# A fused transformer layer on one core: the last stages' loads issued inside the windowed attention, their scalings on ScalarE, additions on GpSimd, BF16 masks and another order of the feed-forward's splitting

## The chip, the cores and the metric

The kernel is one program on one core of a Trainium2 chip. A core has TensorE (PE, matrix products), VectorE (DVE), ScalarE (ACT), GpSimd (POOL) and SyncE (SP, which here issues DMA transfers). Each engine runs its own instructions in order and waits for the others by semaphores. The metric is the device time in microseconds (us) of one execution; the median of several is compared.

## What is computed

Three residual blocks follow one another on `x` of shape (16, 32, 512): 16 batches, 32 channels, 512 points.

```python
x = x + xattn(ctx_4096, layernorm(x), ...)      # two layers of windowed attention over sorted points, then a mix
x = x + attn(layernorm(x))
x = x + ffn(layernorm(x), ...)

# the end of xattn: three 32-channel maps are joined and mixed
h2 = lrelu(instance_norm(h2, (2, 3))); feats2 = h2.max(axis=-1)
h3 = einsum('oc,bcn->bon', W_conv3, concatenate([feats, feats1, feats2], axis=1))
return lrelu(instance_norm(h3, (2,)))

# attn: for each of the 512 points, attention over the 16 batches
q = transpose(x, (2, 0, 1))                     # (512, 16, 32)
prob = softmax(einsum('lnc,lmc->lnm', q, q) / sqrt(32)); msg = einsum('lnm,lmc->lnc', prob, q)
return x + transpose(msg, (1, 2, 0))

# ffn: down(silu(gate(x)) * up(x)), 512 -> 1792 -> 512, the weights integers times a scale for each row
```

## The kernel before

The program is a row of blocks that end in a barrier of all engines. In a block each engine has its list of instructions, written out by hand in the order in which it runs; no scheduler changes it. The blocks are: `sort_and_prepare`, then for each of two layers `gather_windows` and `window_attention`, after the first layer `close_layer`, after the second `finish_on_chip`, and at last `feed_forward`. The change touches the last three stages.

`window_attention` (layer 1) runs through 88 units of 24 points in each of four strips. GpSimd takes the differences of neighbours and centre from the big tile `sorted_rows` (L933, up to three units ahead); SP copies them to where the matmuls need them (`by_head`, L955, and three of four copies of `twice`, L834, called from `double_heads`); ScalarE issues the fourth copy. After the last unit's difference nothing reads `sorted_rows`. TensorE runs a loop over the units, the last two of them written out behind the loop. SP's last issues are the `twice` copies of the last two units.

`finish_on_chip` does, in this order:
- SP loads the mixing weights `w_mix` (2 DMAs, L1483) and the first 64 feature rows into `first`, which lies in `sorted_rows` (8 DMAs of 256 KB, L1487). ScalarE's queue loads the input rows `x_rows` into the tile `room` (4 DMAs, L1575).
- TensorE waits for `w_mix`, turns it and multiplies two averaging matrices (L1501, L1503); only then comes its averaging of the statistics that VectorE has joined (L1505 and L1507). ScalarE copies the turned weights and loads the table of the square root. VectorE has the rest of the statistics in a chain of small steps; the inverse deviation goes by `Newton` (L99 to L105: VectorE, a square root on ScalarE at L94, VectorE again).
- VectorE scales the maxima `hmax` (16 instructions of 256 columns, L1636) and bends them (`bend`, 8 of 512 columns, L1632). TensorE multiplies `first` (L1513) and `hmax` (L1519) by the mixing weights into `products`.
- VectorE takes statistics of `products` (`take_stats`, L1646 and L1649), joins them over the quarters (`join_quarters`, L1656 to L1659, `Newton`), scales `products` into `x1` (16 of 128 columns, L1670), and for each of four quarters bends `x1` (L1676), adds `x_rows` (L1677) and takes statistics again. A second `join_quarters` follows, and the scaling of `x1` into `queries` (16 of 128 columns, L1681).
- ScalarE copies `queries` into `stage` (`make_stage`, L1589). Four steps of attention follow. In a step `score` turns the stage on TensorE (L1533), lays a mask into `banks` (four FP32 matmuls of `ident` by `apart`, L1541) and adds the scores (L1549); VectorE takes maximum and difference (`take_top`), ScalarE the exponential, VectorE sum, division and transposition; `weigh` is TensorE's product with the values (L1560); `take_said` adds the message to `base` on VectorE (L1702). TensorE does `score(i + 1)` ahead of `weigh(i)`. GpSimd adds `x1` and `queries` into `base` (L1494).

`feed_forward` takes statistics once more and scales `x2_quarters` into `normed` on VectorE (16 of 128 columns, L1876). TensorE turns four tiles of it (L1797). For each tile t the turned values are split into three BF16 parts: ScalarE writes the high part (L1825), VectorE the rest (L1882), ScalarE the middle part (L1828), VectorE the low part (L1887). ScalarE's order before is high(0), middle(0), high(1), middle(1) and so on. After the fourth low part the 336 matmuls of gate and up begin (L1806), then the 168 of down (L1814).

## Time and profile before

| | us |
|---|---|
| median of three runs | 1431.87 (1431.85 to 1435.78) |
| the profiled execution: its time | 1427.92 |
| its span in the profile | 1426.0 |
| windowed attention's end to the last stage's start | about 1193.8 |
| start of the gate and up matmuls | 1311.2 |

The span is what the profile covers; 1.9 us lie around it. All times below count from the span's start. TensorE is busy 79% of the span, VectorE 72%, ScalarE 51%, GpSimd 53%, but the two main loops and the feed-forward's matmuls make up nearly all of that. The stretch from 1193.8 to 1311.2 has other limits, and it is there that nearly all edits lie.

### The profile page before, as it was taken

The page shows a single profiled execution, that of the slowest core. Times are in us where ns is not written, and L with a number is a line of the kernel's source. Part 1 is how long each engine was busy: PE and PEld are TensorE (multiplying, and loading weights), DVE is VectorE, ACT ScalarE, POOL GpSimd, SP SyncE. Part 2 cuts the span into 40 slices and gives each one's busy share as a digit, 9 for nine tenths or more (in the row PEclk, how much of TensorE's full clock was granted, in tenths as well). Part 3 has the DMA queues.
Part 4 walks back from the last instruction along what each step waited for, and adds up shares of the span by engine and source line. Part 5 has one row for each costly group of instructions (what it writes and reads, how often), then busy time and mean ns, then how long its engine had stood idle before and what let it go on. Part 6 is the DMA issues. An engine that isn't in the chain of part 4 may idle for free. (4 is left out here: it accounts for less than half of the span.)

```text
span 1426.0 us, 112351 instructions
## 1 busy us (share of the span) xinstructions
PE 1133.5 (79%) x51039; PEld 821.1 (58%) x51050; DVE 1030.5 (72%) x2629; ACT 720.3 (51%) x1417; POOL 749.5 (53%) x619
## 2 busy tenths in 40 slices
PE   3410397999999999679689999999999995164998
PEld 3300134676666766523478888888888883052443
DVE  7999596999999999868456666666666664845341
ACT  5620034666666666423467777777777772022330
POOL 4020014999999999411457777777676760010120
PEclk9755699999999999979799999999999997556999
DMA  7410462223222232266355555555555554002001
GB/s 224 152 30 4 104 144 52 72 73 77 70 72 72 74 76 60 50 150 129 79 127 144 142 143 143 144 144 141 145 144 145 137 136 91 0 3 60 1 1 30
DMA packets 95845, 135.03 MB, mean 95 GB/s; under 512 B 19741, under 2 KB 88953, under 8 KB 95737
## 3 DMA queue, kind: packets, MB, share of 16 engines
q1 hardware_dynamic: 83160, 109.70, 31.2%
q10 hardware_dynamic: 10048, 13.06, 4.3%
q0 software_dynamic: 2528, 11.01, 2.3%
q8 instruction: 45, 0.74, 0.2%
q14 instruction: 64, 0.52, 0.1%
HBM read 42.67 MB, written 4.26 MB: 33 GB/s over the span
## 5 line engine op out<-in xcount | busy, mean ns | idle before, releaser
L987 POOL TENSOR_TENSOR probs<-exps,point_inv 128x480 f32<-128x480 f32 x352 | 358.8, 1040 | 172.1 <-DVE point_inv L1238 162.2
L933 POOL TENSOR_TENSOR shared<-sorted_rows,centre 128x960 f16<-128x960 f32 x170 | 322.5, 1897 | 0.3
L1011 ACT ACTIVATE room<-ps_mapped 128x512 f32<-128x512 f32 x352 | 205.8, 595 | 77.2 <-PE ps_mapped L1124 77.1
L1156 PE MATMUL outs<-probsT,room 128*32 128x30 f32 x16896 | 227.2, 198 | 11.5 <-issue 10.5
L1018 ACT ACTIVATE probsT<-ps_probsT 128x512 f32<-128x512 f32 x352 | 189.7, 589 | 64.0 <-PE ps_probsT L1134 63.8
L1156 PEld LDWEIGHTS outs<-probsT,room 128*32 128x32 f32 x16896 | 196.8, 110 | 36.4 <-issue 28.9
L1134 PE MATMUL ps_probsT<-ident,probs 128*128 128x128 f32 x1408 | 191.3, 279 | 28.5 <-issue 25.7
L1225 DVE TENSOR_REDUCE row_max<-scores 128x32 f32<-128x320 f32 x176 | 84.6, 480 | 170.2 <-PE scores L1102 170.2
L1102 PE MATMUL scores<-by_head,apart_points 128*30 128x40 f16 x16896 | 184.3, 186 | 13.5 <-issue 7.4
L1102 PEld LDWEIGHTS scores<-by_head,apart_points 128*30 128x30 f16 x16896 | 161.6, 92 | 40.6 <-ACT apart_points L1049 18.9
L1134 PEld LDWEIGHTS ps_probsT<-ident,probs 128*128 128x128 f32 x1408 | 152.9, 142 | 41.1 <-issue 31.9
L1035 ACT ACTIVATE exps<-shifted 128x320 f32<-128x320 f32 x176 | 82.9, 471 | 152.3 <-DVE shifted L1227 152.3
L1124 PE MATMUL ps_mapped<-w_near,twice 128*30 128x64 f16 x11264 | 153.8, 195 | 3.7 <-issue 2.8
L727 PE MATMUL products<-hot,room 128*32 128x512 bf16 x1536 | 93.0, 394 | 54.3 <-DVE hot L669 54.1
L1124 PEld LDWEIGHTS ps_mapped<-w_near,twice 128*30 128x30 f16 x11264 | 118.0, 95 | 23.7 <-issue 18.9
L1219 DVE STREAM_TRANSPOSE room<-ps_mapped 128x512 f32<-128x512 f32 x176 | 123.9, 704 | 0.2 <-issue 0.2
L669 DVE TENSOR_SCALAR hot<-ordered,point 128x2048 bf16<-128x2048 f16 x120 | 87.0, 791 | 28.7 <-DMA ordered<-orders_scratch 20.7
L727 PEld LDWEIGHTS products<-hot,room 128*32 128x32 bf16 x1536 | 40.1, 100 | 114.5 <-issue 60.3
L1248 DVE BATCH_NORM_STATS2 hstats<-outs 128x6 f32<-128x240 f32 (+1 forms) x264 | 94.0, 384 | 11.6 <-PE outs L1156 11.6
L1115 PE MATMUL ps_mapped<-apart_points,w_wide 128*128 128x480 f16 x352 | 95.0, 391 | 0.5 <-DVE room L1219 0.5
L1227 DVE TENSOR_TENSOR shifted<-scores,row_max 128x320 f32<-128x320 f32 x176 | 86.5, 492 | 6.0
L1249 DVE TENSOR_REDUCE hmax<-outs 128x24 f32<-128x240 f32 (+3 forms) x176 | 87.5, 497 | 0.0
(327 smaller groups left out, 1401.2 us busy)
## 6 DMA issues: line engine op xcount, KB each, us to landing
by_head<-shared SPq DMA_DIRECT2D x704, 60.0 KB, 4.9
twice<-shared SPq DMA_DIRECT2D x258, 120.0 KB
ordered<-orders_scratch SPq DMA_DIRECT2D x30, 512.0 KB, 8.5
twice<-shared ACTq DMA_DIRECT2D x94, 120.0 KB, 2.6
centre<-feats_scratch SPq DMA_DIRECT2D x64, 128.0 KB
sorted_rows<-in_L_ffn_down_wq POOLq DMA_DIRECT2D x4, 896.0 KB, 4.8
sorted_rows<-in_L_ffn_gate_wq POOLq DMA_DIRECT2D x4, 768.0 KB, 6.0
sorted_rows<-in_L_ffn_up_wq POOLq DMA_DIRECT2D x4, 768.0 KB, 5.2
```

The lines of the kernel that those rows point to most:

```text
L727: ins = nc.tensor.matmul(products[32 * place:32 * place + 32, b % 2, :], by_point[:, s, c, b, :], hot[:, b % 2, c, perm[place], :], start= ...
L933: ins = eng.tensor_tensor(vectors[:, n % VSLOTS].rearrange("p (s c j) -> p s c j", s=STRIPS, j=WIN), unit_rows(sorted_rows, n), unit_centr ...
L987: gp.tensor_tensor(probs[:, n % 2, groups, 0:BLK].rearrange("p b (q j) -> p b q j", q=TRI), exps[:, n % 2, groups].unsqueeze(2).broadcast_ ...
L1011: sc.activation(mapped[:, n % 2, k * PER_MAP:(k + 1) * PER_MAP, :], ps_mapped[k % 2][:].rearrange("p (b o) -> p b o", o=O), ACT.Copy).then ...
L1018: sc.activation(probsT[:, n % 2, bank], ps_probsT[bank][:], ACT.Copy).then_inc(probsT_ready, 1)
L1102: ins = mm(out.rearrange("p (h j) -> p h j", h=HEADS), apart[:, at:at + BLK], by_head[:, slot, :, point * WIN:(point + 1) * WIN], start=(q ...
L1115: ins = mm(there.rearrange("p e (q j) -> p e q j", q=TRI), g["w_wide"][:, part, :], points, start=(part == 0), stop=(part == 1), skip_grou ...
L1124: ins = mm(ps_mapped[k % 2][32 * h:32 * h + BLK, i * O:(i + 1) * O], twice[:, slot, h // 2, points], w_near[:, h, :], start=True, stop=Tru ...
L1134: ins = nc.tensor.transpose(ps_probsT[bank][:, i, :], probs[:, slot, group * HEADS:(group + 1) * HEADS, :] .rearrange("p h c -> p (h c)"), ...
L1156: ins = mm(outs[slot][go * O + oh * C:go * O + (oh + 1) * C, gh * DATA + e * BLK:gh * DATA + (e + 1) * BLK], mapped[:, slot, strip * SUBS ...
L1219: vec.transpose(mapped[:, n % 2, k * PER_MAP:(k + 1) * PER_MAP, :].rearrange("p b o -> p (b o)"), ps_mapped[k][:]).then_inc(mapped_ready, 1)
L1248: vec.bn_stats(hstats[:, pair, gh, u, :], outs[n % 2][:, gh * DATA:gh * DATA + points * WIN])
```

## The change

- **Loads.** `finish_on_chip` no longer loads. A new function `load_tail` issues the same 14 DMAs on SP's queue at the end of `window_attention` of layer 1, behind a wait for the last difference. All three tiles now lie in `sorted_rows` (`tail_tiles`). TensorE waits once for all of `first`, ahead of the first product, and does its averaging of the joined statistics ahead of the work on `w_mix`.
- **Scalings.** The 16 scalings of `hmax`, the 16 of `x1` and 7 of the 16 of `queries` are ScalarE activations, `scale * x + bias` with both taken from a tile, a value for each partition; VectorE makes the bias in one small instruction ahead of each set (`away_scaled`, `q_away`). In the feed-forward ScalarE scales tiles 1 and 3 of `normed`, VectorE tiles 0 and 2.
- **Additions.** The four additions of `x_rows` are GpSimd's. VectorE bends quarter t+1 ahead of the statistics of quarter t.
- **First stage.** `stage` 0 is copied by VectorE, stages 1 to 3 by ScalarE as before.
- **Masks.** GpSimd casts `ident` and `apart` to BF16 at the block's start, and the four mask matmuls of each `score` take these.
- **Splitting.** In the feed-forward ScalarE's order is high(0), high(1), middle(0), high(2), middle(1), high(3), middle(2), middle(3).

```diff
+def load_tail(engine, g, sorted_rows):
+    first, w_mix, x_rows = tail_tiles(sorted_rows)
+    for copy in range(2):
+        engine.dma_start(w_mix[:, :, copy, :], g["w_mix"].rearrange("o (k f) -> o k f", k=2)).then_inc(g["w_mix_in"], 16)
+    for t in range(RT):
+        some = g["feats"][0:64, t * BPT:(t + 1) * BPT, :]
+        for half in range(2):
+            engine.dma_start(first[64 * half:64 * half + 64, t * BPT:(t + 1) * BPT, :],
+                             some[:, :, half * STRIP:(half + 1) * STRIP]).then_inc(g["first_in"], 16)
+    for quarter in range(4):
+        engine.dma_start(x_rows[quarter * C:(quarter + 1) * C],
+                         g["x"][:, :, quarter * P:(quarter + 1) * P].rearrange("b c l -> c b l")).then_inc(g["x_in"], 16)
...
+            if layer == 1:
+                sp.wait_ge(vectors_ready, NUNITS)
+                load_tail(sp, g, sorted_rows)
...
         def _(pool):
-            pool.wait_ge(queries_ready, 1)
+            nc.gpsimd.tensor_copy(one_hot[:], g["ident"][:])
+            nc.gpsimd.tensor_copy(mask[:], g["apart"][:]).then_inc(mask_ready, 1)
+            pool.wait_ge(g["x_in"], 64)
+            for t in range(FOUR):
+                pool.wait_ge(x_bent, t + 1)
+                nc.gpsimd.tensor_tensor(of_four(x1, t), of_four(x_rows, t), of_four(x1, t), ALU.add).then_inc(x_added, 1)
+            pool.wait_ge(queries_ready, 2)
...
-                    mm(banks[:, quarter, 0:ITS * 32], g["ident"][:], g["apart"][:], start=True, stop=False,
+                    mm(banks[:, quarter, 0:ITS * 32], one_hot[:], mask[:], start=True, stop=False,
...
+            act.wait_ge(shift_ready, 1)
+            for pair in range(PAIRS):
+                for gh in range(GH):
+                    ins = sc.activation(hmax[:, pair, gh], hmax[:, pair, gh], ACT.Identity,
+                                        bias=away_scaled[:, pair, gh:gh + 1], scale=rstd[:, pair, gh:gh + 1])
+                ins.then_inc(normed_ready, 1)
             q_newton.on_scalar(act, eps_ready, 2, 2)
+            mixed = products[:].rearrange("p t (b l) -> p (t b) l", b=4)
+            act.wait_ge(q_ready, 1)
+            for t in range(FOUR):
+                for b in range(4 * t, 4 * t + 4):
+                    ins = sc.activation(x1[:, b, :], mixed[:, b, :], ACT.Identity, bias=q_away[:, 0, b:b + 1],
+                                        scale=q_rstd[:, b:b + 1])
+                ins.then_inc(fused_ready, 1)
...
+            for b in range(ON_VECTOR, B):
+                ins = sc.activation(queries[:, b, :], x1[:, b, :], ACT.Identity, bias=q_away[:, 1, b:b + 1],
+                                    scale=q_rstd[:, b:b + 1])
...
+            bend_mixed(0)
             for t in range(FOUR):
+                if t + 1 < FOUR:
+                    bend_mixed(t + 1)
+                dve.wait_ge(x_added, t + 1)
                 ins = take_stats(x1, t)
             join_quarters(1, ins)
-            for b in range(B):
+            for b in range(ON_VECTOR):
...
+            act.wait_ge(away_ready, 1)
+            normalise(1)
+            normalise(3)
+            high_part(0)
+            for t in range(1, RT):
+                high_part(t)
+                middle_part(t - 1)
+            middle_part(RT - 1)
```

SP's list, before, from the last copies of the windowed attention to the last load of `finish_on_chip` (branches, `L81` and `L74` are block ends and barriers):

```order
L834 DMA twice<-shared 64x960 x6
L864 UNCONDITIONAL_BRANCH
L75 UNCONDITIONAL_BRANCH
L81 ISA
L74 UNCONDITIONAL_BRANCH
L1480 UNCONDITIONAL_BRANCH
L1483 DMA w_mix<-in_L_xattn_W_conv 32x2x64 x2
L1487 DMA sorted_rows<-feats_scratch 64x4x256 x8
```

The same place on SP in the changed kernel:

```order
L857 DMA twice<-shared 64x960 x6
L837 DMA sorted_rows<-in_L_xattn_W_conv 32x2x64 x2
L841 DMA sorted_rows<-feats_scratch 64x4x256 x8
L844 DMA sorted_rows<-in_x 32x16x128 x4
L887 UNCONDITIONAL_BRANCH
```

All 14 loads stand ahead of the barrier now, behind the last `twice` copies in the same queue.

VectorE's list, before, at the scaling, bending, adding and statistics of `x1` (the tile is printed as `x`):

```order
L105 TENSOR_TENSOR q_rstd<-q_rstd,q_work 128x16
L1670 TENSOR_SCALAR x<-mix_products,q_mean,q_rstd 128x128 x16
L1676 SCALAR_TENSOR_TENSOR x<-x 128x512
L1677 TENSOR_TENSOR x<-room,x 128x512
L1646 BN_STATS quarter_parts<-x 128x6 x4
L1649 BN_AGGR quarter_stats<-quarter_parts 128x2 x4
```

The same place on VectorE in the changed kernel:

```order
L105 TENSOR_TENSOR q_rstd<-q_rstd,q_work 128x16
L1700 SCALAR_TENSOR_TENSOR q_away<-q_mean,q_rstd 128x16
L1710 SCALAR_TENSOR_TENSOR x<-x 128x512 x2
L1684 BN_STATS quarter_parts<-x 128x6 x4
L1687 BN_AGGR quarter_stats<-quarter_parts 128x2 x4
L1710 SCALAR_TENSOR_TENSOR x<-x 128x512
```

The 16 scalings have gone to ScalarE and the additions to GpSimd; two bends stand ahead of the first statistics.

ScalarE's list in the changed kernel at the start of the feed-forward, where before it held only the square root and then L1825 and L1828 in turn:

```order
L94 ACTIVATE ff_work<-ff_work 128x16
L1871 ACTIVATE ff_normed<-shared,ff_away,ff_rstd 128x128 x8
L1877 ACTIVATE normedT<-ff_banks 128x4x128 x2
L1882 ACTIVATE normedT<-normed_rest 128x4x128
L1877 ACTIVATE normedT<-ff_banks 128x4x128
L1882 ACTIVATE normedT<-normed_rest 128x4x128
```

Eight scalings stand ahead of the first high part, and two high parts ahead of the first middle part.

## Rows read from the trace of the kernel before

**Rows 1.** Stages: us, busy (instructions) by engine, granted TensorE clock, DMA share, GB/s.

```profile
1193.80:1203.80 10.00, 2.00 (x8) 1.72 (x9) 2.90 (x13) 1.95 (x5) 0.00 (x0) 0.50 1.01 192
1203.80:1219.20 15.40, 9.62 (x64) 1.64 (x64) 15.13 (x59) 0.00 (x0) 0.00 (x0) 0.83 0.41 83
...
1222.90:1238.70 15.80, 0.00 (x0) 0.00 (x0) 15.32 (x57) 0.00 (x0) 0.00 (x0) 0.50 0.00 0
...
1242.40:1247.80 5.40, 0.00 (x0) 0.00 (x0) 4.21 (x17) 1.12 (x2) 1.08 (x1) 0.50 0.01 2
...
1298.90:1311.20 12.30, 3.78 (x16) 2.74 (x18) 9.36 (x25) 5.74 (x9) 0.00 (x0) 0.64 0.39 84
1311.20:1421.00 109.80, 109.27 (x493) 49.44 (x502) 34.88 (x48) 25.82 (x43) 16.19 (x14) 0.99 0.03 8
```

**Rows 2.** Timeline, attention's end to Newton: start, us, engine, instruction, [idle before, releaser].

```profile
1168.40 6.58 SPq L834 DMA_DIRECT2D twice<-shared  x6
...
1199.02 0.29 PEld L1501 LDWEIGHTS mix_misc<-ident,w_mix 32*128 32x128 f32 x2 [6.92 <-DMA w_mix<-in_L_xattn_W_conv]
...
1200.44 0.29 DVE L1619 TENSOR_SCALAR shift<-mix_sums,b_scaled 128x16 f32<-128x16 f32 x1 [5.79 <-PE mix_sums L1505]
...
1200.67 1.28 ACT L94 ACT_TABLE_LOAD   x1
...
1202.69 0.21 ACT L94 ACTIVATE norm_work<-norm_work 128x16 f32<-128x16 f32 x1 [0.73 <-DVE norm_work L99]
```

**Rows 3.** Groups of ScalarE by form: count, busy us, mean ns, idle before.

```profile
L1841 ACT ACTIVATE sig<-ff_banks,ff_scales 128x512 f32<-128x512 f32 x14 | 9.6, 687 | 35.7 <-PE ff_banks L1806 35.7
...
L1344 ACT ACTIVATE room<-turned 128x256 bf16<-128x256 f32 x8 | 2.6, 381 | 6.3 <-PE turned L1334 6.3
...
L1596 ACT ACTIVATE values<-attn_turned 128x512 f32<-128x512 f32 x4 | 2.4, 588 | 1.0 <-PE attn_turned L1533 1.0
...
L766 ACT ACTIVATE to_heads<-ident 128x128 f32<-128x128 f32 x2 | 0.6, 310 | 32.2 <-PEq L74 32.2
...
L1580 ACT ACTIVATE average<-mix_misc 128x128 f32<-128x128 f32 x1 | 0.3, 283 | 0.0
```

**Rows 4.** Groups of VectorE by form, 1190 to 1311.

```profile
L1702 DVE TENSOR_TENSOR shared<-mix_products,room 128x128 f32<-128x128 f32 x16 | 4.8, 371 | 4.0 <-PE mix_products L1560 4.0
...
L1681 DVE TENSOR_SCALAR queries<-x,q_mean,q_rstd 128x128 f32<-128x128 f32 x16 | 4.2, 338 | 0.0
```

**Rows 5.** Group of GpSimd by form, whole span.

```profile
L1494 POOL TENSOR_TENSOR room<-x,queries 128x512 f32<-128x512 f32 x4 | 5.0, 1276 | 65.2 <-DVE queries L1681 65.2
```

**Rows 6.** Timeline of the quarters of `x1` on VectorE: one of four, and the next.

```profile
1229.52 0.87 DVE L1646 BATCH_NORM_STATS2 quarter_parts<-x 128x6 f32<-128x128 f32 x4
1230.42 0.38 DVE L1649 BATCH_NORM_AGGREGATE quarter_stats<-quarter_parts 128x2 f32<-128x6 f32 x4
1230.72 0.66 DVE L1676 SCALAR_TENSOR_TENSOR x<-x 128x512 f32<-128x512 f32 x1
```

**Rows 7.** Timeline of TensorE at the windowed attention's end and in the attention over batches.

```profile
1185.97 0.26 PE L1156 MATMUL outs<-probsT,room 128*32 128x30 f32 x5 [2.44 <-issue]
...
1248.72 1.92 PE L1541 MATMUL mix_products<-apart,ident 128*128 128x128 f32 x8
...
1268.37 0.35 PE L1560 MATMUL mix_products<-attnT,values 32*32 32x32 f32 x12 [1.96 <-issue]
...
1279.30 0.40 PE L1560 MATMUL mix_products<-attnT,values 32*32 32x32 f32 x26 [2.56 <-issue]
```

**Rows 8.** DMA queues from 1265 to 1269: packets, MB, share of 16 engines.

```profile
q8 instruction: 1, 0.02, 1.5%
```

**Rows 9.** DMA queues from 1205 to 1210, while the loads run.

```profile
q1 hardware_dynamic: 1020, 0.98, 96.9%
q8 instruction: 1, 0.02, 1.9%
```

**Rows 10.** Chain that ended last, in the feed-forward's splitting.

```profile
1303.77 0.63 ACT normedT L1828
```

More of the change, by code:

```diff
@@ L1434, in finish_on_chip @@
         rstd, work = sb("norm_rstd", [P, PAIRS, GH]), sb("norm_work", [P, 3, PAIRS, GH])
-        first = sorted_rows[:, 0:B * STRIP].rearrange("p (b n) -> p b n", b=B)
-        w_mix, w_first, w_last = sb("w_mix", [C, 2, 2, 64]), sb("w_first", [P, C]), sb("w_last", [P, C])
+        first, w_mix, x_rows = tail_tiles(sorted_rows)
+        w_first, w_last = sb("w_first", [P, C]), sb("w_last", [P, C])
         average = g["average4"]
-        x_rows, base = (g["room"][:, i * B * QL:(i + 1) * B * QL].rearrange("p (b l) -> p b l", b=B) for i in range(2))
+        away_scaled, q_away = sb("away_scaled", [P, PAIRS, GH]), sb("q_away", [P, 2, B])
+        one_hot, mask = (ctx.enter_context(nc.sbuf_tensor(name, [P, P], BF16)) for name in ("one_hot", "mask_half"))
+        base = g["room"][:, 0:B * QL].rearrange("p (b l) -> p b l", b=B)
         x1, queries = sb("x1", [P, B, QL]), sb("queries", [P, B, QL])
@@ L1452, in finish_on_chip @@
         turned = ctx.enter_context(nc.psum_tensor("attn_turned", [P, ITS, P], F32))
-        w_in, x_in = sem("w_in"), sem("x_in")
-        first_in = [sem(f"first_in{t}") for t in range(FOUR)]
         w_turned, w_ready = sem("w_turned"), sem("mix_w_ready")
@@ L1478, in of_four @@
             return tile[:, 4 * t:4 * t + 4, :].rearrange("p b l -> p (b l)")
-        @block.sync
-        def _(sp):
-            for copy in range(2):
-                sp.dma_start(w_mix[:, :, copy, :], g["w_mix"].rearrange("o (k f) -> o k f", k=2)).then_inc(w_in, 16)
-            for t in range(FOUR):
-                some = g["feats"][0:64, t * BPT:(t + 1) * BPT, :]
-                for half in range(2):
-                    sp.dma_start(first[64 * half:64 * half + 64, t * BPT:(t + 1) * BPT, :],
-                                 some[:, :, half * STRIP:(half + 1) * STRIP]).then_inc(first_in[t], 16)
         @block.gpsimd
         def _(pool):
-            pool.wait_ge(queries_ready, 1)
+            nc.gpsimd.tensor_copy(one_hot[:], g["ident"][:])
[5 more added lines that the diff above has]
+            pool.wait_ge(queries_ready, 2)
             for t in range(FOUR):
@@ L1573, in _ @@
             sc = nc.scalar
-            for quarter in range(4):
-                act.dma_start(x_rows[quarter * C:(quarter + 1) * C],
-                              g["x"][:, :, quarter * QL:(quarter + 1) * QL].rearrange("b c l -> c b l")).then_inc(x_in, 16)
             act.wait_ge(w_turned, 1)
@@ L1683, in _ @@
             ins.then_inc(queries_ready, 1)
+            dve.wait_ge(queries_ready, 2)
+            whole = queries[:]
+            vec.tensor_copy(stage[:, 0], bass.AP(whole.tensor, whole.offset, [whole.ap[0], [1, SPAN], [QL, B]]))\
+                .then_inc(first_stage_ready, 1)
             flat = "p q r c -> p (q r) c"
@@ L1821, in _, with normalise, high_part @@
             newton.on_scalar(act, eps_ready, 1, 1)
-            for t in range(RT):
+            def normalise(t):
+                for b in range(4 * t, 4 * t + 4):
+                    ins = nc.scalar.activation(normed[:, b, :], x2_quarters[:, b, :], ACT.Identity,
+                                               bias=away_scaled[:, b:b + 1], scale=rstd[:, b:b + 1])
+                ins.then_inc(odd_normed, 1)
+            def high_part(t):
                 act.wait_ge(turned_ready, t + 1)
@@ L1873, in _ @@
             newton.on_vector(dve, link, banks[:, 5, 0:B], rstd[:], eps_ready, 1)
-            for t in range(RT):
+            vec.scalar_tensor_tensor(away_scaled[:], mean[:], -1.0, rstd[:], ALU.mult, ALU.mult).then_inc(away_ready, 1)
+            for t in range(0, RT, 2):
                 for b in range(4 * t, 4 * t + 4):
```

61 lines of the change are left out of this document (35 added, 26 removed).

## The prediction, made before the change was timed

> **What bounds the kernel now.** I read the stages first [rows 1]. The change touches only 1193.8 to 1311.2, and there no engine is the bound for long: they take turns. From 1193.8 to 1203.8 the DMA engines are the busy ones (share 1.01, 192 GB/s) and VectorE works 2.90 of 10.0 us. From 1203.8 to 1238.7 VectorE is nearly full (15.13 of 15.40, then 15.32 of 15.80) while ScalarE and GpSimd stand still (0.00 and 0.00). From 1242.4 to 1247.8 VectorE scales `queries` and ScalarE then copies the stage. In the feed-forward's head, 1298.9 to 1311.2, VectorE has 9.36 of 12.3 and ScalarE 5.74, in turn. Then TensorE is full to the end (109.27 of 109.8). So each us taken from this stretch is a us of the kernel, as long as its successor is not held by something else. The timeline of the start shows the first wait: TensorE's work on `w_mix` begins at 1199.02, 6.92 idle, released by the DMA, and VectorE's `shift` at 1200.44 has waited 5.79 for the averaging behind it [rows 2].
>
> **The sum is made against the profiled execution, 1427.92.** The three timed runs lie above it by 3.9 to 7.9, so I subtract the same gain from their median, 1431.87.
>
> **Loads, 4.5 gained.** VectorE had waited 5.79 when `shift` began at 1200.44 [rows 2]; the averaging and its semaphores need 0.7 of that. In the changed list the averaging comes first on TensorE, so `shift` stands at 1195.35: 5.1 sooner. Behind it come the turning of `w_mix` and the product of the averages, 1.15, then three copies on ScalarE, 0.5, and the table load, 1.28 [rows 2]. That ends at 1198.15. The square root, at 1202.69 before, would now be wanted at 1197.6. It comes 0.55 late: 5.1 - 0.55 = 4.5. If the table load had room, 5.1; if the first work on cold code is slower, 3.9. Are the loads there in time? SP issues its last `twice` copies from 1168.40 for 6.58 [rows 2], so the 14 loads start at 1175. They are 3.1 MB; at 192 GB/s [rows 1] that is 16 us, to about 1192, ahead of 1195.2. `x_rows`, last in the queue, is needed 30 us later. The `twice` copies stand ahead in the same queue, and their data is not wanted before 1179.6. SP has nothing else to do before the barrier.
>
> **Scaling of `hmax`, 1.1 gained.** Of the stage of 15.4 [rows 1] 0.5 are the last Newton steps and 4 x 1.2 the statistics behind [rows 6]: 16 scalings and 8 bends take VectorE 10.1. Now ScalarE scales and VectorE bends behind it, so ScalarE sets the pace. Its price isn't in the trace: no activation there has both scale and bias from a tile. The nearest rows: 256 columns from PSUM with constants, 381 ns; at 512 columns a scale from a tile costs 687 against 588 with constants, 0.1 more [rows 3]. With 0.1 for each of two operands, an SBUF source (310 against 283 at 128 columns [rows 3]) and 0.1 of overlap of neighbours it is 0.59 long and 0.49 apart; with 0.1 for both together 0.39 apart. I take 0.49, since a second operand is a second read. 0.25 for the new bias instruction (its like take 0.2 to 0.25), 15 x 0.49 + 0.59 = 7.9, and the last bend 0.7 [rows 6]: 8.9 to 9.0 against 10.1. Ends: 0.2 and 2.7. The last four products on TensorE end behind the first statistics either way.
>
> The Trainium skill (ScalarE: Activation LUTs, What ACT_TABLE_LOAD costs) puts each pointer operand at about 93 ns, with 186 ns + 0.833 ns a column below it. It speaks against this edit: by it the pace is 0.49 and the gain 1.1, where a price of one operand for both would give 2.7. The trace has only the single scale, 99 ns, which agrees as far as it goes.
>
> **Scaling and adding of `x1`, 5.4 gained.** Before: 15.8 from 1222.9 [rows 1]. Now ScalarE scales 128 columns from PSUM, 283 + 2 x 100 = 0.48 long, 0.38 apart [rows 3]; a quarter is ready each 1.53 from 1.86 on (bias 0.22 and a start of 0.04 included). VectorE bends it (0.66), GpSimd adds in 1.28 [rows 5], and VectorE takes statistics, whose start-to-start with what follows is 1.20 (1229.52 to 1230.72 [rows 6]). In order: bend 0 ends 2.6; add 0 ends 3.9; bend 1 3.4 to 4.1; statistics 0 to 5.3; bend 2 to 6.0; statistics 1 to 7.1; bend 3 to 7.8 (its quarter is ready at 6.4); add 3 to 9.1; statistics 3 to 10.4. 15.8 - 10.4 = 5.4. With 0.28 apart VectorE is the bound and it is 6.0.
>
> **`queries` and first stage, 1.5 gained.** Before 5.4 [rows 1]: 4.2 scalings (16 of 338 ns with 0.08 of overlap [rows 4]) and a copy of 1.04. Now bias 0.22, then the slower of 7 on ScalarE (6 x 0.39 + 0.49 = 2.8) and 9 on VectorE (2.4), then VectorE's strided copy of 512 columns. A strided addition of 128 takes 371 ns with overlap, 0.3 [rows 4], so 1.2 is the upper end; a plain 512-column pass is 0.66 [rows 6]. I take 0.8: 3.9. Ends: 1.0 and 2.2.
>
> **Masks, 2.2 gained.** Eight passes for four FP32 products take 1.92, at half the clock [rows 7]. Four BF16 products are at most four such passes, 0.96; I take 0.6, so each `score` is shorter by 1.3. In the first of four steps that is on the path. In the later ones TensorE meets waits of another kind: five times between 1258 and 1289 it stands for up to 2.56 with no releaser ("issue", two of them in [rows 7]), and each time one 16 KB packet of the instruction queue has gone shortly before (1.5% of 4 us x 16 engines = 0.96 long [rows 8]). So it runs out of code. Arriving sooner at such a point gains only what the request of the packet moves. I count 1.1 for the first step and a third of 1.3 for each of three others, 2.4, less 0.2 where the first `weigh` waits for VectorE anyway. Ends: 0.5 and 4.5. GpSimd's casts stand 50 us ahead of their use.
>
> **Feed-forward's head, 2.4 gained.** Before, 16 scalings (4.2), then the four tiles' parts in a chain of ScalarE and VectorE: 12.3 [rows 1], 11.9 without the start of the first matmul. Now bias 0.22; VectorE has tiles 0 and 2 at 2.3, ScalarE tiles 1 and 3 at 1.9 and 3.5 (8 at 0.39 apart). ScalarE's first high part thus waits for its own scalings, until 3.5, where before the first rest ran at 4.2. From there ScalarE alternates high and middle at 0.5 to 0.6 each [rows 3, 10] and VectorE rest and low at 0.6; with two high parts ahead neither waits long: rest 0 at 4.1, and eight VectorE passes with two gaps end at 9.4. 11.9 - 9.4 = 2.4. Ends: 1.7 and 3.2.
>
> **The new cost, 1.7 lost.** The loads now run beside the last two units of the windowed attention, which stand behind the loop in fresh code: TensorE waited 2.44 there at 1185.97 with no releaser [rows 7], and much the same once more. Three packets of code fall into 1176 to 1191. While the loads ran before, such a packet took 1.9% of 80 us = 1.52, and not 0.96 [rows 8, 9]: 0.56 more for each, 1.7. Nothing hides it: VectorE's last maxima wait for these products. If a packet also waits longer for its turn, up to 5; if it slips between, 0.3.
>
> Sum: 4.5 + 1.1 + 5.4 + 1.5 + 2.2 + 2.4 - 1.7 = 15.4. From 1427.92 that is 1412.5, from the median 1416.5.
>
> **The rivals.**
> - *ScalarE and GpSimd are slow helpers.* If GpSimd's addition and VectorE's bend can't run together and the activations are 0.1 longer still, `hmax` loses 0.5 and the two other sets give up 3.5 to 4.5: gain about 11, 1421. For it: no row has GpSimd's 512-column addition beside a bend; 1.28 was taken with VectorE idle [rows 5]. Against it: in the main loop both engines run side by side.
>  The Trainium skill (GPSIMD Engine Reference, Specifications) says that GpSimd's SBUF interfaces are shared with VectorE and that it contends with VectorE instructions that have two SBUF inputs. A bend is such an instruction. By that rule each of three overlaps of about 0.5 is added, 1.5 less gain; no row here decides it.
> - *Code starves beside the loads.* The three packets wait their turn in a full queue: 3 x 2.5 more, gain 8 to 9, 1423. Against it: only 0.56 more in [rows 9].
> - *All is cheaper.* Operands from tiles cost 0.1 together, and the requests for code move with the shorter masks: + 1.6 + 0.6 + 0.3 + 2.0, gain about 20, 1412.
> - *Slower.* The granted clock in the feed-forward is 0.99 over 109.8 us [rows 1] and 0.50 in much of the stretch before. TensorE now reaches the feed-forward after lighter work. At half clock each us of full-speed matmuls costs another. If the rise came later by more than 15.4 us of such work, the kernel would be slower; a stage wholly at 0.50 costs over 100. Against it: before, the rise came within 3 us of the first matmul.
> - *The loads don't come early.* If the wait for the last difference or the queue held SP until the barrier, the first term would go: 1421. The last difference is made by 1163, so I give it nothing of its own.
>
> **How the numbers follow.** Forecast 0.63, slow helpers 0.13, starving code 0.10, all cheaper 0.12, slower 0.02. The range 1410.0 to 1421.5 takes in the ends of the terms (not all on one side), the 1421 of the first rival, and most of the cheap case; it also allows for the 3.9 between profiled and median run. A change of 0.3%, 4.3 us, is about what a measurement of this kernel can tell from none. Faster by more: all cases but the slower one and the far end of starving code, 0.96; same 0.02; slower 0.02.
>
> **What would show it.** `shift` about 5 us earlier after the barrier, with no DMA wait, and a square root that waits for the table load; 16 activations on `hmax` 0.49 apart, those on `x1` 0.38 apart; 10.4 from Newton to the averaging where 15.8 stood; three or four waits of TensorE with no releaser still in the attention over batches; the head of the feed-forward 9.8 and not 12.3 long; the last two units of the windowed attention 1.7 longer. It is wrong above all if the activations with two operands from tiles are priced otherwise, or if the waits for code change.

## The result, and the profile after

The changed kernel takes 1424.39 us (median of five runs, 1421.96 to 1428.99) against 1431.87 before: ratio 0.9946, 95% interval 0.9929 to 0.9962. It is faster by 7.5, half of the 15.4 forecast, and its time lies outside the range of 1410.0 to 1421.5. The profiled execution took 1422.07, its span is 1419.9.

The sum of the prediction can be laid beside the trace stage by stage. A stage is the time from one instruction to the next that both kernels have. The first mark, VectorE's maxima of unit 85, stands ahead of all the waits that matter below.

| stage | before | after | gain | forecast |
|---|---|---|---|---|
| maxima of unit 85 to the last stage's first statistics | 13.89 | 21.69 | -7.80 | -1.7 |
| from there to the square root | 8.80 | 4.30 | 4.50 | 4.5 |
| to the first inverse deviation of `products` | 20.23 | 19.08 | 1.15 | 1.1 |
| to the averaging over `x1` | 15.80 | 10.92 | 4.88 | 5.4 |
| to the turning of stage 0 | 9.10 | 7.52 | 1.58 | 1.5 |
| attention over batches, to the feed-forward's statistics | 42.95 | 42.25 | 0.70 | 2.2 |
| feed-forward's statistics | 8.13 | 8.15 | -0.02 | 0 |
| feed-forward's head | 12.30 | 9.27 | 3.03 | 2.4 |
| sum | | | 8.0 | 15.4 |

The spans differ by 6.1, 1.9 less than this sum: 1.0 had already gone by the maxima of unit 85, 0.8 of it before the first load is issued, and 0.9 goes in the feed-forward's matmuls. Both are within chance: over all kernels run here the maxima of unit 85 come at 1177.1 to 1184.3, and the time from the first gate matmul to the end is 114.8 to 117.0. One row of the table is far off, the first.

Timeline of TensorE at the windowed attention's end, changed kernel: start, us, engine, line, instruction, in brackets the idle time before it and its releaser. The rows of before that answer to it are [rows 7].

```profile
1183.07 0.44 PE L1182 MATMUL outs<-probsT,room 128*32 128x30 f32 x27
1186.98 0.50 PE L1182 MATMUL outs<-probsT,room 128*32 128x30 f32 x35 [3.48 <-issue]
...
1194.01 0.32 PE L1182 MATMUL outs<-probsT,room 128*32 128x30 f32 x5 [5.54 <-issue]
1194.27 1.97 PE L1160 MATMUL ps_probsT<-ident,probs 128*128 128x128 f32 x8
1196.17 0.61 PE L1171 MATMUL outs<-centre_in,w_centre 128*64 128x240 f16 x4
1197.02 1.50 PE L1182 MATMUL outs<-probsT,room 128*32 128x30 f32 x109 [0.24 <-ACT probsT L1044]
1200.64 0.38 PE L1182 MATMUL outs<-probsT,room 128*32 128x30 f32 x19 [2.12 <-issue]
1203.50 0.61 PE L1524 MATMUL mix_sums<-pair_stats,average 128*128 128x16 f32 x2 [2.48 <-DVE pair_stats L1658]
```

The same place before:

```profile
1182.23 0.50 PE L1156 MATMUL outs<-probsT,room 128*32 128x30 f32 x35 [0.18 <-issue]
...
1186.16 1.09 PE L1134 MATMUL ps_probsT<-ident,probs 128*128 128x128 f32 x8
...
1191.70 0.53 PE L1156 MATMUL outs<-probsT,room 128*32 128x30 f32 x19 [1.92 <-issue]
```

Three waits without a releaser stand there in both kernels. They were 0.18, 2.44 and 1.92; they are 3.48, 5.54 and 2.12, together 6.6 longer. Counted over TensorE's matmuls and weight loads in their order, they stand exactly 256 instructions apart in both kernels, and TensorE goes on 2.6 to 2.9 us behind the start of a 16 KB packet on the instruction queue each time it stood for over 1 us. The eight turnings behind the second wait take 1.97 and not 1.09. The granted clock fell to 0.50 at about 1187.3 before and at about 1187.8 now; the turnings stood ahead of that fall and now stand behind it, as TensorE comes to them 8 us later. The windows show what ran beside: us, busy (instructions) of PE, PEld, DVE, ACT, POOL, clock, DMA share, GB/s.

```profile
1180.00:1188.00 8.00, 3.83 (x247) 3.21 (x250) 1.59 (x5) 2.93 (x7) 1.98 (x2) 0.99 1.11 234
1188.00:1194.00 6.00, 0.48 (x34) 0.34 (x25) 0.00 (x0) 0.59 (x2) 0.00 (x0) 0.50 0.93 164
```

In the second stretch hardly anything but the DMA engines works (TensorE 0.48 of 6.0). And the queues from 1184 to 1188 (packets, MB, share of 16 engines):

```profile
q1 hardware_dynamic: 1038, 0.91, 111.4%
q8 instruction: 1, 0.02, 2.1%
```

One code packet stands among 1038 packets of the loads. Its own transfer takes 2.1% of 4 us x 16 = 1.35. That is close to the 1.52 I had read [rows 9], and it explains none of the loss: what counts is when it starts. The starts of the single packets in the trace give it, with the maxima of unit 85 as the common mark:

| kernel | loads in flight | packet 1 after the mark | packet 1 to 2 | 2 to 3 | mark to last stage |
|---|---|---|---|---|---|
| before | none | -0.09 | 3.44 | 5.75 | 13.89 |
| changed | 3.1 MB, to 1194 | 3.11 | 7.22 | 6.72 | 21.69 |

Each of the first two packets starts 3 to 4 us late and TensorE, which runs in fresh code here, stands for it.

What the change was meant to do shows in these rows: VectorE's `shift`, the table load and square root on ScalarE, and its 16 scalings.

```profile
1202.68 0.77 DVE L1658 BATCH_NORM_AGGREGATE pair_stats<-hstats 128x2 f32<-128x66 f32 x2 [0.67 <-PEq L74]
1204.14 0.29 DVE L1661 TENSOR_SCALAR shift<-mix_sums,b_scaled 128x16 f32<-128x16 f32 x1 [0.70 <-PE mix_sums L1524]
...
1205.69 1.28 ACT L94 ACT_TABLE_LOAD   x1
1206.98 0.22 ACT L94 ACTIVATE norm_work<-norm_work 128x16 f32<-128x16 f32 x1
1208.84 7.98 ACT L1610 ACTIVATE hmax<-hmax,away_scaled,norm_rstd 128x256 f32<-128x256 f32 x16 [1.64 <-DVE away_scaled L1670]
```

`shift` stands 1.46 behind the first statistics and not 6.55 [rows 2], 5.1 sooner; the square root starts the moment the table is loaded; the scalings take 7.98 where 7.9 was forecast.

### The profile page after: what moved, and what is told of

Its sections match the earlier page's. It is cut to its first block and busy times, and to the rows that moved or that the text cites. A ratio compares the mean times of both kernels' runs of the same rounds, so it can differ in the third digit from the quotient of the medians.

```text
span 1419.9 us, 112338 instructions
## 1 busy us (share of the span) xinstructions
PE 1131.9 (80%) x51034; PEld 818.7 (58%) x51034; DVE 1016.0 (72%) x2583; ACT 738.7 (52%) x1463; POOL 754.8 (53%) x625
## 5 line engine op out<-in xcount | busy, mean ns | idle before, releaser
L727 PEld LDWEIGHTS products<-hot,room 128*32 128x32 bf16 x1536 | 40.2, 100 | 114.8 <-issue 60.2
```

Source lines behind the costliest of these rows:

```text
L727: ins = nc.tensor.matmul(products[32 * place:32 * place + 32, b % 2, :], by_point[:, s, c, b, :], hot[:, b % 2, c, perm[place], :], start= ...
```

## Experiments

Each kernel ran beside the kernel before on the same chip, whose median was 1430.91, 1428.21 and 1428.79 in the three sets; so ratios are compared and not times. A kernel for which a single execution is given is read by its trace alone. The edits are shown shortened, without the lines that only split a function or a semaphore. "Mark to last stage" is the column above.

**All loads behind the barrier again.**

```
 window_attention, sync:
-            if layer == 1:
-                sp.wait_ge(vectors_ready, NUNITS)
-                load_tail(sp, g, sorted_rows)
 finish_on_chip:
+        @block.sync
+        def _(sp):
+            load_mix(sp, g, sorted_rows)
+            load_first(sp, g, sorted_rows)
+            load_rows(sp, g, sorted_rows)
```

> The changed kernel with all 14 loads put back behind the barrier, on SyncE's queue in the same order; everything else is as changed. Theory (TensorE's code packets wait their turn among the loads): the two long waits with no releaser at the windowed attention's end, 3.48 and 5.54 us in the changed kernel, fall back to about 0.3 and 2.4, and the statistics of the last stage begin about 8.0 us earlier. Then w_mix lands 4 to 5 us behind the barrier again, the square root comes about 4.0 later against it, and the whole is 4 faster than the changed kernel: about 1420.4. Rival (the later end has another cause that moved along, the place of the code or chance from run to run): the attention's end stays as late, only the 4 are lost, about 1428.

1420.99, ratio 0.9940 (0.9919 to 0.9962).

```profile
1187.85 0.26 PE L1189 MATMUL outs<-probsT,room 128*32 128x30 f32 x5 [2.16 <-issue]
...
1194.18 0.38 PE L1189 MATMUL outs<-probsT,room 128*32 128x30 f32 x19 [2.19 <-issue]
```

The waits are 2.16 and 2.19, the first is gone, and mark to last stage is 13.91, that of the kernel before to 0.02. So it is the loads, not the other edits nor the place of the code. By stages the kernel gets 7.8 back and pays 1.35 at the square root (5.65 for 4.30) and 2.7 at the products behind, for which TensorE waits until all of `first` is there: 3.7 better, expected 4.0. The sum agrees, its parts don't: all 4.0 had been expected at the square root, but TensorE has `w_mix` 2.7 behind the last stage's first statistics, where the kernel before has it 5.1 behind them. The medians lie 2.4 further under their own kernel before than those of the changed kernel, but the ratios, 0.9940 and 0.9946, can't be told apart; the verdict rests on the trace.

**Only the 32 KB of `w_mix` early.**

```
 window_attention, sync:
-                load_tail(sp, g, sorted_rows)
+                load_mix(sp, g, sorted_rows)
 finish_on_chip:
+        @block.sync
+        def _(sp):
+            load_first(sp, g, sorted_rows)      # one semaphore for each quarter
+            load_rows(sp, g, sorted_rows)
```

> The changed kernel with only the two small loads of w_mix (32 KB together) issued in the windowed attention; the eight loads of first and the four of x_rows follow behind the barrier on SyncE's queue, first with a semaphore for each quarter. Theory: the 8.0 us of waits for code go, and w_mix is there in time, so the 4.5 of the loads stay: about 1416.4. first lands quarter by quarter until about 11 us behind the barrier; TensorE needs it for the statistics of products 16 us behind it, so nothing is lost; at most 1 us. Rival (the waits for code do not come from the loads): about 1424, or above it by what the later first costs.

1416.98, ratio 0.9903 (0.9876 to 0.9930). Mark to last stage is 13.37, the square root comes 4.30 behind it. Both gains are there together, the loads' 4.5 and a windowed attention that isn't held; it is 13.9 under its own kernel before, near the 15.4 that were forecast. The late `first` costs 1.04 (20.12 where the changed kernel has 19.08):

```profile
1195.00 0.38 PE L1192 MATMUL outs<-probsT,room 128*32 128x30 f32 x19 [2.23 <-issue]
1197.86 0.61 PE L1539 MATMUL mix_sums<-pair_stats,average 128*128 128x16 f32 x2 [2.48 <-DVE pair_stats L1673]
1202.05 1.93 PE L1552 MATMUL mix_products<-sorted_rows,w_first 64*32 64x512 f32 x8 [1.87 <-DMA sorted_rows<-feats_scratch]
1204.33 1.82 PE L1552 MATMUL mix_products<-sorted_rows,w_first 64*32 64x512 f32 x8 [0.35 <-DMA sorted_rows<-feats_scratch]
```

**The edit of the loads alone, on the kernel before.**

```
 window_attention, sync:
+            if layer == 1:
+                sp.wait_ge(vectors_ready, NUNITS)
+                load_tail(sp, g, sorted_rows)
 finish_on_chip, tensor:
-            pe.wait_ge(w_in, 32)
+            pe.wait_ge(aggregated, 1)
+            mm(of_batches[0], g["average"][layer][:], strip_stats[:, :, :, 0], start=True, stop=True).then_inc(mean_done, 1)
+            pe.wait_ge(g["w_mix_in"], 32)
```

> The kernel before with the edit of the loads alone: all 14 issued at the windowed attention's end, the averaging of the joined statistics first on TensorE. Theory: 8.0 lost in the attention's end, 4.5 gained behind the barrier: 3.5 slower than the kernel before, about 1435.4. Rival (my forecast's price of 1.7 for the loads beside the code): 2.8 faster, about 1429.

1431.53, ratio 1.0007 (0.9992 to 1.0021; ten executions).

```profile
1185.83 0.50 PE L1182 MATMUL outs<-probsT,room 128*32 128x30 f32 x35 [2.40 <-issue]
1193.96 0.32 PE L1182 MATMUL outs<-probsT,room 128*32 128x30 f32 x5 [6.83 <-issue]
```

The trace has both halves as expected: mark to last stage 22.15, 8.3 longer, the square root 4.31 and not 8.80 behind it. The times allow -1.1 to +3.0: the 2.8 gained by my price is excluded, the 3.5 lost lies just outside as well. Taken alone the edit was worth nothing.

**The four loads of `x_rows` behind the barrier,** `w_mix` and `first` (2.1 MB) early.

```
 window_attention, sync:
-                load_tail(sp, g, sorted_rows)
+                load_mix(sp, g, sorted_rows)
+                load_first(sp, g, sorted_rows)
 finish_on_chip, sync:
+            load_rows(sp, g, sorted_rows)
```

> The changed kernel with the four loads of x_rows (1 MB of 3.1) moved behind the barrier; w_mix and first stay in the windowed attention. Theory that a packet waits as long as transfers stand ahead of it: the queue is empty at about 1188 instead of 1193, so the first long wait (3.48) stays and the second (5.54) falls to about 2.4: some 4 faster, about 1420.4. Rival that each packet pays a fixed price beside loads: the second wait, which began at 1188.47, hardly changes, about 1424.

1419.88, ratio 0.9932 (0.9907 to 0.9957); the ratios can't tell it from the changed kernel, the trace can (mark to last stage 17.87 for 21.69). The waits are 2.13 and 2.63, so the second fell from 5.54 as expected; the transfers end at about 1188, and the second packet starts at 1187.63. The first wait, expected to stay at 3.48, is 2.13; it is 2.31 to 3.48 in the five kernels with more loads there, so 3.48 was a high draw.

**`x_rows` loaded twice.**

```
     for quarter in range(4):
         engine.dma_start(x_rows[quarter * C:(quarter + 1) * C], ...)
+    for quarter in range(4):
+        engine.dma_start(spare[quarter * C:(quarter + 1) * C], ...)
```

> The changed kernel with x_rows loaded twice in the windowed attention, the second copy into spare columns: 4.2 MB instead of 3.1, the same length of queue entries. Theory (the second packet of code comes only when the loads are through): the transfers last some 6 us longer, to about 1199 instead of 1193, and the second wait with no releaser grows from 5.54 to about 11. Rival (a packet has a fixed added wait of 3 to 4 us beside loads, however many stand behind): the second wait stays near 5.5 and the third, 2.12, grows to about 5, since loads now run beside it too.

A single execution, 1425.74. TensorE:

```profile
1189.02 0.58 PE L1186 MATMUL outs<-probsT,room 128*32 128x30 f32 x35 [2.31 <-issue]
...
1197.15 0.32 PE L1186 MATMUL outs<-probsT,room 128*32 128x30 f32 x5 [6.31 <-issue]
...
1203.78 0.53 PE L1186 MATMUL outs<-probsT,room 128*32 128x30 f32 x19 [1.92 <-issue]
```

My theory in its first form fell. Transfers last until about 1202, yet the second packet starts at 1194.36, in their midst, and the wait grows by 0.8 and not by 5.5. The rival wanted a third wait near 5; it is 1.92, but its packet starts at 1201.18, when all but the last few transfers are through, so this run doesn't decide it. A packet doesn't wait for the end of the loads; its delay is bounded.

**Never more than two large loads under way.**

```
+        if k >= 2:
+            engine.wait_ge(g["loaded"][k % 2], 16 * (k // 2))
         engine.dma_start(out, src).then_inc(g["loaded"][k % 2], 16)
```

> The changed kernel with its twelve large loads issued one by one, so that never more than two (512 KB, about 2.7 us of transfer) are under way. From one packet of code to the next TensorE took 3.44 us without loads, 7.2 to 8.3 beside a full queue, no matter how much stood behind it. If a packet waits behind what is already handed to the DMA engines, it is now later by at most 2.7: 4 to 6 from the first to the second packet. If any load beside it costs a fixed 4 us, 7.5 to 8. SyncE's issuing lasts longer and may hold the barrier, so the whole time says little.

A single execution.

```profile
1183.25 0.50 PE L1187 MATMUL outs<-probsT,room 128*32 128x30 f32 x35 [0.72 <-issue]
1187.26 0.32 PE L1187 MATMUL outs<-probsT,room 128*32 128x30 f32 x5 [2.71 <-issue]
...
1194.44 0.53 PE L1187 MATMUL outs<-probsT,room 128*32 128x30 f32 x19 [2.89 <-issue]
```

The first packet starts 0.17 after the mark and the second 4.53 after the first, inside the 4 to 6 of "it waits behind what is already handed over" and far from the 7.5 to 8 of a fixed price. The kernels together:

| kernel | packet 1 after the mark | packet 1 to 2 | mark to last stage |
|---|---|---|---|
| no loads beside (all behind the barrier; `w_mix` alone) | -0.22; 0.09 | 3.44; 3.44 | 13.91; 13.37 |
| two loads in flight | 0.17 | 4.53 | 16.93 |
| 2.1 MB, queue empty at 1188 | 2.07 | 4.73 | 17.87 |
| 3.1 MB | 3.11 | 7.22 | 21.69 |
| loads alone on the kernel before, 3.1 MB | 2.58 | 7.74 | 22.15 |
| 4.2 MB | 1.87 | 8.25 | 21.72 |

Packet 1 meets a full queue in all kernels with 2.1 MB or more and is 1.9 to 3.1 late there. For packet 2 the other kernels give the scatter: 3.38 to 4.14 in all seven without loads beside it, 7.22 to 8.25 in all five with a full queue (two more kernels with the changed kernel's loads have 7.38 and 8.21). So the delay follows the backlog only up to a full queue, 4 to 5 us a packet, and 4.2 MB are no worse than 3.1. Which buffer holds the packet back no run shows.

**All loads at the end of the attention, but behind the last packet of code.**

```
+                load_mix(sp, g, sorted_rows)
+                sp.wait_ge(probsT_ready, 2 * NUNITS + 2)
+                load_first(sp, g, sorted_rows)
+                load_rows(sp, g, sorted_rows)
```

> The changed kernel with w_mix loaded as early as there, and the loads of first and x_rows issued in the windowed attention too, but behind a wait for ScalarE's last copy of probabilities, which comes about 5 us ahead of the barrier's end, when the last packet of code is on its way. Theory (what counts is whether a packet stands behind transfers): the waits of TensorE stay at 0.2, 2.2 and 2.2, and first is there 5 to 6 us sooner than with the loads behind the barrier, which takes away the 1.0 that the products lost there: about 1 under that kernel, 1416. Rival (the last packet is caught by the new transfers): the third wait grows by 1 to 3 us, and the time is 1417 to 1419.

1418.51, ratio 0.9936 (0.9916 to 0.9955). The waits are as without loads (2.44, 2.19), the products lose nothing (19.08), and the kernel is still slower than expected for a reason I had left out:

```profile
1189.50 0.53 PE L1195 MATMUL outs<-probsT,room 128*32 128x30 f32 x19 [2.19 <-issue]
1197.41 0.61 PE L1537 MATMUL mix_sums<-pair_stats,average 128*128 128x16 f32 x2 [7.38 <-DVE pair_stats L1671]
```

7.38 where 2.48 stood. SyncE needs some 10 us to issue twelve loads, and the barrier waits for it. A transfer moved ahead of a barrier takes its issue time with it.

**The same for `first` alone, half on SyncE and half on ScalarE;** `w_mix` early, `x_rows` behind the barrier.

```
 window_attention, sync:
+                load_mix(sp, g, sorted_rows)
+                sp.wait_ge(probsT_ready, 2 * NUNITS + 2)
+                load_first(sp, g, sorted_rows, 0)
 window_attention, scalar:
+            if layer == 1:
+                act.wait_ge(probsT_ready, 2 * NUNITS + 2)
+                load_first(act, g, sorted_rows, 1)
```

> As the kernel with w_mix alone early, but first is issued at the end of the windowed attention, behind ScalarE's last copy of probabilities, half by SyncE and half by ScalarE; x_rows behind the barrier. In the run with all twelve loads at that place SyncE needed 11 us to issue them and so held the barrier: TensorE stood 7.4 us before the last stage where it stood 2.5 otherwise. Four issues on each of two queues take 2.6 us, less than the 3.5 that TensorE still works. Expected: waits for code 0.2, 2.2 and 2.2, 2.5 ahead of the averaging, the statistics of products 10.5 behind the square root (11.8 in the kernel with w_mix alone early): 1.0 under that kernel, 1416. Rival: the transfers catch the last packet of code, or the issues hold ScalarE at the barrier: 1418 to 1419.

1414.64, ratio 0.9901 (0.9885 to 0.9917, five executions): clearly ahead of the changed kernel's 0.9946. SyncE's and ScalarE's issues, and TensorE:

```profile
1189.05 3.38 SPq L845 DMA_DIRECT2D sorted_rows<-feats_scratch  x4
...
1189.06 4.32 ACTq L845 DMA_DIRECT2D sorted_rows<-feats_scratch  x4
...
1186.56 0.26 PE L1196 MATMUL outs<-probsT,room 128*32 128x30 f32 x5 [2.17 <-issue]
1192.80 0.38 PE L1196 MATMUL outs<-probsT,room 128*32 128x30 f32 x19 [1.80 <-issue]
1195.65 0.61 PE L1542 MATMUL mix_sums<-pair_stats,average 128*128 128x16 f32 x2 [2.48 <-DVE pair_stats L1676]
```

The issues take 3.4 and 4.3 and not the 2.6 expected, but the waits stay at their old size, the barrier isn't held (2.48), and the products come at 19.08. Against the kernel with `w_mix` alone early the stages show 1.0 gained at the products and 0.65 lost ahead of the last stage (14.02 for 13.37; without loads it is 13.37 to 14.10 from kernel to kernel); the ratios, 0.9901 and 0.9903, can't tell these two apart.

**Masks alone, on the kernel before,** and **each BF16 mask written twice** (the line with + repeated).

```
-                    mm(banks[:, quarter, 0:ITS * 32], g["ident"][:], g["apart"][:], start=True, stop=False,
+                    mm(banks[:, quarter, 0:ITS * 32], one_hot[:], mask[:], start=True, stop=False,
```

> The kernel before with the BF16 masks alone. Two readings of the attention over batches, from the first turning of the stage on TensorE to the first statistics of the feed-forward, 42.95 us before: by the forecast 2.2 shorter; if every arrival at the end of a code packet is given back in the wait behind it, only what the first step saves and nothing in the others, 0.7 to 1.1 shorter. The whole: 0.7 to 2.2 under the kernel before.

> The kernel before with BF16 masks, each of the four written twice, so that TensorE's list is as long as before (8 instructions for the masks of a score) but 0.7 us shorter in time. If the length of the list decides (the packets end at the same instructions as before), the waits with no releaser stand at the same instructions, each longer by what the masks saved: the attention over batches is shorter by the first step's 0.7 alone. If time decides, it is shorter by up to 2.8.

The masks alone: 1429.99, ratio 1.0006 (0.9992 to 1.0020), no gain that can be measured; the attention over batches takes 42.32, 0.63 less. With each mask twice it takes 42.24, 0.71 less. So a mask product that is 1.3 shorter (0.60 for 1.92) gives 0.7 in all, whether the list is 16 instructions shorter or not. (Over all kernels with BF16 masks and the whole of the products the stage takes 41.15 to 42.73, mean 42.1, and 42.87 and 42.95 without, so the two single readings can't be told from 0.2 or from 1.8; the 2.2 forecast lies outside all eleven.) TensorE's waits, masks alone:

```profile
1265.23 1.52 PE L1564 MATMUL mix_products<-attnT,values 32*32 32x32 f32 x127 [2.18 <-issue]
1268.67 0.21 PE L1564 MATMUL mix_products<-attnT,values 32*32 32x32 f32 x1 [1.92 <-issue]
...
1275.62 0.34 PE L1553 MATMUL mix_products<-stage 32*32 32x32 f32 x10 [1.98 <-issue]
1279.45 0.34 PE L1564 MATMUL mix_products<-attnT,values 32*32 32x32 f32 x10 [2.23 <-issue]
```

The waits without a releaser sum to 10.6 (five, with 2.25 for the last) where the kernel before has 8.6. TensorE works 5.3 less in the stage (19.42 for 24.75); 1.9 of that comes back in these waits and 2.8 in longer waits for VectorE. So the second reading, "given back in the wait behind it", holds for the sum and only in part for the place. With each mask twice the waits stand within one or two instructions of where the kernel before has them, counted as above, with one more among them, and they sum to 10.9: it is the length of the list that places them.

**Half of the products with the values left out.**

```
-                for run in range(ITS):
+                for run in range(ITS // 2):
```

> The changed kernel with half of the products of probabilities and values left out in the attention over batches (64 of 128 in each of four steps), so the message is wrong. TensorE's busy time falls by 4 x 0.75 = 3.0, its list by 512 instructions, two packets of code. If TensorE's work sets the pace, the attention over batches falls from 42.25 to about 39.3; if the packets of code do, about 4 us for each where nothing else waits, to about 34 to 36.

A single execution. Windows over the attention over batches, changed kernel and this one:

```profile
1244.50:1286.75 42.25, 19.37 (x1056) 16.11 (x1056) 19.15 (x40) 8.20 (x13) 4.66 (x4) 0.50 0.01 3
```

```profile
1241.50:1273.88 32.38, 16.25 (x800) 13.21 (x800) 19.16 (x40) 8.19 (x13) 4.66 (x4) 0.50 0.02 4
```

TensorE works 3.1 less, VectorE as much as before, and the stage is 9.9 shorter, more than even the theory of packets had (34 to 36). The rest stands in the waits without a releaser: the changed kernel has five, 10.3 together, and this one has two, 1.31 and 1.96, so 7.0 less. From one packet to the next it is 3.6 to 4.4 here (they start at 1249.93, 1253.53, 1257.91, 1261.73 in the changed kernel), and two fewer start. TensorE's list, more than its work, sets the pace of this stage.

**Additions of `x_rows` back on VectorE.**

```
-                nc.gpsimd.tensor_tensor(of_four(x1, t), of_four(x_rows, t), of_four(x1, t), ALU.add).then_inc(x_added, 1)
+                vec.tensor_tensor(of_four(x1, t), of_four(x_rows, t), of_four(x1, t), ALU.add).then_inc(x_added, 1)
```

> The changed kernel with the four additions of x_rows back on VectorE, ahead of the bend of the next quarter; the scalings stay on ScalarE. If GpSimd's addition lengthened the bend beside it (1.26 us for one, 0.78 for two others, 0.69 alone), all four bends now take 0.66 to 0.70. The stage of x1 is then 1.77 to the first bend, four bends and four additions at 0.65 and four statistics at 1.2, some 12.0 to 12.5, where it is 10.9 with GpSimd; the whole 1.1 to 1.6 slower than the changed kernel.

A single execution. The stage of `x1` takes 11.77, 0.85 more than with GpSimd and a little less than expected. VectorE's bends, in the changed kernel beside GpSimd's additions, and here without them:

```profile
1227.83 0.69 DVE L1710 SCALAR_TENSOR_TENSOR x<-x 128x512 f32<-128x512 f32 x1 [1.57 <-ACT x L1618]
1229.23 1.26 DVE L1710 SCALAR_TENSOR_TENSOR x<-x 128x512 f32<-128x512 f32 x1 [0.70 <-ACT x L1618]
...
1231.60 0.78 DVE L1710 SCALAR_TENSOR_TENSOR x<-x 128x512 f32<-128x512 f32 x1
```

```profile
1229.02 0.69 DVE L1706 SCALAR_TENSOR_TENSOR x<-x 128x512 f32<-128x512 f32 x1 [1.57 <-ACT x L1614]
...
1230.43 0.68 DVE L1706 SCALAR_TENSOR_TENSOR x<-x 128x512 f32<-128x512 f32 x1
...
1232.81 0.68 DVE L1706 SCALAR_TENSOR_TENSOR x<-x 128x512 f32<-128x512 f32 x1
```

The 1.26 belongs to the bend that began 0.55 into an addition (1228.68 to 1229.94 on GpSimd) and ran beside it for 0.71; the two of 0.78 met only the last 0.23 of one. Without additions no bend is longer than 0.69.

## Why the prediction was wrong, step by step

- **The new cost, 1.7: the step that failed.** It measured 7.8. I saw the right collision, counted the right packets, and priced them with the wrong quantity. 0.56 for each was the growth of a packet's own transfer time [rows 8, 9]. Even that was read from one packet of each kind: with the queue idle the packets of before take 0.93 to 1.34, so most of the 0.56 can be scatter. And the number holds no waiting for a turn. What was needed was how long after it is wanted a packet starts, and before no packet that TensorE stood for had met a queue of that length: the one of [rows 9] went while TensorE waited for data anyway. The row could not carry a point value, and "up to 5" was too low an end. The rival "code starves beside the loads" named the cause and nearly its size (7.5 more in three packets, 1423; it was 6.1 more, in two); it deserved more than 0.10. What spoke against it was again "only 0.56 more". In fact two packets were late by 3 to 4 each, which made TensorE's waits 6.6 longer, and eight turnings that came to stand at half clock added 0.9.
- **Masks, 2.2: mis-sized, 0.7.** My own argument, that an arrival sooner at the end of a packet gains only what the request moves, was right, but I still counted a third of each later step. The runs show nothing of it, as far as readings that differ by 1.6 from kernel to kernel can. The first step is 1.3 shorter up to the first maximum (3.03 for 4.33), and over the whole stage about 0.7 is left.
- **Loads, 4.5: right** (4.50), with the square root waiting for the table load as foretold. "The loads are there in time" was right too: they end at 1193.9, and the products begin at 1205.7. It was their price elsewhere that was missing.
- **`hmax`, 1.1: right** (1.15). The 16 activations are 0.49 apart and 585 ns long. The price of two operands from tiles was the choice here, and the 585 fits a second operand that costs as much as the first.
 By the Trainium skill (ScalarE: Activation LUTs, What ACT_TABLE_LOAD costs) the estimate is 186 + 0.833 x 256 + 2 x 93 = 585 ns. The trace has exactly this.
- **`x1`, 5.4: 4.9.** The activations are cheaper than thought (5.69 for 16, 0.35 apart), but one bend lasted 0.57 longer beside GpSimd's addition and two others 0.09 each.
 The Trainium skill (GPSIMD Engine Reference, Specifications) states this contention for VectorE instructions with two SBUF inputs. The trace agrees, at 0.75 and not the 1.5 I had worked out under that rival.
- **`queries` and first stage, 1.5: right** (1.58). VectorE's strided copy takes 0.60.
- **Feed-forward's head, 2.4: 3.0.** Over all runs the old order takes 11.89 to 12.31, the new one 9.27 to 9.69; so 2.2 to 3.0, with the clock's rise somewhere inside.
- **Slower, by the feed-forward's clock: not seen.** The first 24 matmuls take 6.14 to 8.02 over all runs, with the old head and the new (7.59 and 6.47 in the two kernels that changed the masks only). The spread is the same with either head, so it is taken for chance, and the profiled run of before had the best draw, 6.14.

With 7.8 for 1.7 and 0.7 for 2.2 the sum would have been 7.8, against 7.5 measured.

## What to carry to other kernels

A transfer that is moved to an earlier place must be weighed against everything that uses the DMA engines there, and code is among it: TensorE in straight code with many small matmuls lives on one 16 KB packet for each 256 instructions, and a full queue of loads beside it held two packets back by 3 to 4 us each. Move early only what is waited for (32 KB here, of 3.1 MB), put the rest behind the last packet or behind the barrier, and count the issue time when a barrier follows. In a stage where waits without a releaser recur every 256 instructions, fewer instructions help (512 fewer: 9.9 us) and shorter ones hardly do (four masks, each 1.3 us shorter: 0.7 us); and a price for contention must come from the time something starts, not from how long it takes.

## What the hardware showed that was not expected

- A code packet that starts 3.4 to 4.1 us behind its predecessor with an idle queue starts 7.2 to 8.3 behind it in a full one, though its own transfer takes 1.35, as much as the slowest of the idle queue (1.34).
 The Trainium skill (Runtime: NRT & Kernel Launch, Instruction fetch mechanics) has blocks of 256 instructions, which agrees, and calls the cost of crossing one mostly hidden. Here TensorE stands about 2 us at most crossings without any load beside it, and up to 7.05 beside loads (the kernel with the additions on VectorE).
- Leaving out 512 small instructions that are worth 3.1 us of TensorE's time shortened a stage by 9.9 us.
- A bend of 0.69 took 1.26 when it ran beside a GpSimd addition for 0.71 us.
- Eight turnings of 128 columns took 1.97 at a granted clock of 0.50 and 1.09 at 1.00. The length of the wait ahead of them doesn't tell which: they took 1.97 behind 5.54, and also behind 2.63 (`x_rows` behind the barrier) and 2.71 (two loads in flight), and 1.09 behind 2.44.
